# A windowed top-k attention kernel: blocks of 8 heads x 4 queries x 4 streams, and token-wise work at 256 tokens

## What was changed

A block is now 8 heads x 4 queries x 4 streams: each batch row of 2048 tokens is cut into four streams of 512, and a block takes 4 neighbouring queries of each. Its 128 partitions see 3 + 64 = 67 key columns, those of another stream for each quarter of the partitions. Four blocks are a group as before (64 queries, 16 of each stream). A step of the loop is a super-block of four groups (256 tokens), all token-wise work is done once for each, and the value and denominator products of the four groups are issued together. The Relu on distances, the copy of HT and the separate end of a group go; the loop is unrolled in the program.

```diff
-BLK = P // NH
-SPAN = BLK - 1 + WINDOW
+NS = 4
+SLEN = T // NS
+QB = P // (NS * NH)
+SPAN = QB - 1 + WINDOW
 GB = 4
+NU = 4
+SQ = NU * GQ
+TOK = NS * SQ
+SUPERS = B * T // TOK
+GROUPS = SUPERS * NU
...
-            with eng.Fori(LAG, PAIRS - 1) as i:
+            for i in range(SUPERS + LAG):
                 body(i)
...
             def scores(i, u):
-                    t.matmul(pS[u], co("minus_head"), spans, start=True, stop=False)
+                    for s in range(NS):
...
+                        t.matmul(o[s * PQ:(s + 1) * PQ], co("minus_head"), spans, start=False, stop=False)
                     for k in range(GB):
-                        keys = bass.ds(column(i, u) + k * BLK, SPAN)
-                        last = t.matmul(pS[u][:, k], A[:, u, k].rearrange("p h t -> p (h t)"), Q[:, keys],
-                                        start=False, stop=(k == GB - 1))
+                        for s in range(NS):
+                            at = column(i, u) + s * SLEN + k * QB
+                            last = t.matmul(o[s * PQ:(s + 1) * PQ, k], A[:, u % 2, s, k * QB:(k + 1) * QB].rearrange("p t h -> p (t h)"),
+                                            Q[:, at:at + SPAN], start=False, stop=(k == GB - 1))
...
+            def context(i):
+                    need(pe, wt_copied, NU * i + NU)
+                    for s in range(NS):
+                        for e in range(2):
+                            for h in range(4):
+                                t.matmul(pD[h * PQ:(h + 1) * PQ, s * SQ:(s + 1) * SQ], ones[:, e, :],
+                                                WT[:, :, s, :, 2 * h + e], start=(e == 0), stop=(e == 1))
...
-            def positive(n, u):
-                    a.activation(Y[:, u], Y[:, u], ACT.Relu).then_inc(chain, 1)
...
-            def frame(i, u):
-                    g.tensor_copy(HV[:, u], HT[:, bass.ds(column(i, u), P)]).then_inc(frame_copied, 1)
...
             def take8(r, u, between=None):
-                    v.match_replace(R[:, u, k], found[:, k], src[:, u, k], TAKEN).then_inc(marked, 1)
+                    v.match_replace(R[:, u % 2, k], found[:, k], src[:, u % 2, k],
+                                    TAKEN).then_inc(marked if r < ROUNDS - 1 else group_taken, 1)
-            def end_group(n, u):
-                    dve.wait_ge(marked, (u + 1) * GB * ROUNDS)
-                    dve.sem_inc(group_taken)
...
             def body(i):    # PE
-                values(i - 1, 1)
+                n = NU * i
                 scores(i, 1)
-                weights_t(2 * i - 1, 1)
                 normed_t(i - 2)
-                context(i - 1, 1)
+                weights_t(n - 1, 3)
                 feed_forward(i - 2)
-                norms(i)
-                values(i, 0)
-                scores(i + 1, 0)
-                weights_t(2 * i, 0)
-                attention(i - 1)
-                context(i, 0)
+                context(i - 1)
+                scores(i, 2)
+                weights_t(n, 0)
+                norms(i)
+                scores(i, 3)
+                weights_t(n + 1, 1)
+                values(i)
+                attention(i - 1)
+                scores(i + 1, 0)
+                weights_t(n + 2, 2)
```

More of the change, by code:

```diff
@@ L37 @@
 UT = UNIT // P
+UCOL = UNIT // NS
+TILES = B * T // P
 ROUNDS = TOPK // 8
@@ L157, in build @@
[L157 to L166, removed]
+        W = sb("W", [P, SLOTS, P])
+        WT = sb("WT", [P, SLOTS, NS, QB, NH])
@@ new lines, in build @@
+        V = sb("V", [P, NS, 2, P])
+        DEN = sb("DEN", [P, TOK])
+        LD = sb("LD", [P, TOK])
+        RD = sb("RD", [P, TOK])
+        CN = sb("CN", [P, TOK])
+        ND = sb("ND", [P, 2, TOK])
+        two = sb("two", [P, 1])
+        CR = sb("CR", [P, TOK])
+        LQ = sb("LQ", [P, TOK])
+        IQ = sb("IQ", [P, TOK])
+        QH = sb("QH", [P, TOK])
+        G0 = sb("G0", [P, TOK])
+        G = sb("G", [P, TOK])
+        CG = sb("CG", [P, TOK])
+        O = sb("O", [P, TOK])
+        X1 = sb("X1", [P, 2, D])
@@ new lines, in build @@
+        stats2 = sb("stats2", [P, 2, 6])
+        mv2 = sb("mv2", [P, 2, 2])
+        lnv2 = sb("lnv2", [P, 2])
+        rstd2 = sb("rstd2", [P, 2])
+        minus_mean = sb("minus_mean", [P, 2])
+        shift2 = sb("shift2", [P, 2])
+        XN2 = sb("XN2", [P, 2, D])
+        H2 = sb("H2", [P, TOK])
+        OUT = sb("OUT", [P, 2, D])
+        bank = [ctx.enter_context(nc.psum_tensor(f"bank{k}", [P, 512], F32)) for k in range(8)]
+        pS = [bank[v][:, 0:GB * SPAN].rearrange("p (k j) -> p k j", k=GB) for v in range(2)]
@@ L169, in build @@
+        pW = [bank[2 + v][:, :].rearrange("p (k c) -> p k c", k=GB) for v in range(2)]
+        pV = bank[4][:, :]
+        pC = bank[5][:, 0:TOK]
+        pD = bank[5][:, TOK:2 * TOK]
+        pN = bank[6][:, 0:TOK]
+        pH = bank[6][:, TOK:2 * TOK]
+        pA = bank[7][:, 0:2 * D].rearrange("p (c d) -> p c d", c=2)
+        pT = bank[7][:, 2 * D:4 * D]
+        pY = bank[7][:, 2 * D:4 * D].rearrange("p (c d) -> p c d", c=2)
+        pM = [bank[2][:, 16:20], bank[7][:, 0:4]]
         x_loaded = [sem(f"x_loaded{w}") for w in range(B * UNITS)]
@@ L210, in build @@
         dist2_ready = sem("dist2_ready")
-        chain = sem("chain")
+        ln_ready = sem("ln_ready")
         group_taken = sem("group_taken")
@@ L289, in _ @@
             for w in range(B * UNITS):
-                rows = x[w // UNITS, (w % UNITS) * UNIT:(w % UNITS + 1) * UNIT, :]
+                rows = x[w * UNIT:(w + 1) * UNIT, :]
                 sp.dma_start(X[:, w * UT:(w + 1) * UT, :],
@@ L322, in expand @@
             def expand(i, u):
-                n = 2 * i + u
-                if known(n, 2 * PAIRS):
+                n = NU * i + u
+                if known(n, GROUPS):
                     need(pool, scores_ready, n - 1)
[L327 to L330, removed]
@@ L375, in gated, with shift, ahead @@
                     need(pool, att_ready, k)
-                    g.tensor_tensor(O[:], CG[:], Q[:, bass.ds(column(k), P)], ALU.mult).then_inc(o_ready, 1)
+                    g.tensor_tensor(O[:].rearrange("p (s t) -> p s t", s=NS),
+                                    CG[:].rearrange("p (s t) -> p s t", s=NS),
+                                    streams(Q, column(k), SQ), ALU.mult).then_inc(o_ready, 1)
             def hebbian(k):
-                if known(k, PAIRS):
+                if known(k, SUPERS):
                     need(pool, gate_ready, k + 1)
                     need(pool, qh_copied, k + 1)
-                    need(pool, o_ready, k)
+                    need(pool, newton_step, 4 * k)
                     g.tensor_tensor(G[:], G0[:], QH[:], ALU.mult).then_inc(heb_ready, 1)
-            def body(i):
[L386 to L389, removed]
+            def shift(k):
+                if known(k, SUPERS):
+                    need(pool, rstd2_ready, k + 1)
+                    g.tensor_tensor(shift2[:], minus_mean[:], rstd2[:], ALU.mult).then_inc(shift2_ready, 1)
+            def ahead(i, u):
+                if u + 2 < NU:
+                    expand(i, u + 2)
+                else:
+                    expand(i + 1, u + 2 - NU)
+            def body(i):
+                n = NU * i
+                exponent(n - 1, 3)
+                distance(n, 0)
+                ahead(i, 0)
+                if i == 0:
                     for w in range(AHEAD, B * UNITS):
                         squares(w)
-                frame(i, 0)
-                frame(i, 1)
+                exponent(n, 0)
+                distance(n + 1, 1)
+                ahead(i, 1)
                 refined(i - 1)
+                exponent(n + 1, 1)
                 scaled(i - 1)
-                exponent(2 * i, 0)
-                distance(2 * i + 1, 1)
+                distance(n + 2, 2)
                 gated(i - 1)
+                ahead(i, 2)
+                exponent(n + 2, 2)
+                distance(n + 3, 3)
+                ahead(i, 3)
+                shift(i - 1)
                 hebbian(i)
-                expand(i + 1, 1)
             for w in range(AHEAD):
@@ L407, in _ @@
             expand(0, 1)
[L408 removed]
+            run(body)
         @block.scalar
@@ L503, in distance @@
             def distance(n, u):
-                if known(n, 2 * PAIRS):
-                    need(act, chain, 2 * n + 2)
-                    a.activation(Y[:, u], Y[:, u], ACT.Exp, scale=0.5)
+                if known(n, GROUPS):
+                    need(act, ln_ready, n + 1)
+                    a.activation(Y[:, u % 2], Y[:, u % 2], ACT.Exp, scale=0.5)
             def left_out(n, u):
-                if known(n, 2 * PAIRS):
-                    need(act, group_taken, n + 1)
-                    a.activation(U[:, u], R[:, u], ACT.Relu, bias=eps[:, 3:4],
+                if known(n, GROUPS):
+                    need(act, group_taken, GB * (n + 1))
+                    a.activation(U[:, u % 2], R[:, u % 2], ACT.Relu, bias=eps[:, 3:4],
@@ L526, in values @@
```

(221 more changed lines are left out.)

302 lines of the change are left out of this document (124 added, 178 removed).

## What the kernel has to compute

```python
h = layernorm(x) * (1 + ca) + sa
q = relu(einsum('btd,nde->btne', h, enc_q)); v = relu(einsum('btd,nde->btne', h, enc_v))
metric = dynamic_metric(q)                       # one row of 128 for each batch
for head in range(NH):                           # each query sees itself and 63 keys before it
    diff = q_h[:, idx, :] - q_h[:, :, None, :]
    dist = where(mask, sqrt((diff * diff * m_h).sum(-1) + 1e-8), inf)
    topd, top_idx = the 32 smallest of the 64 distances
    infl = exp(-topd); infl /= infl.sum(-1) + 1e-8
    context = infl @ neighbor_v + 0.1 * gate * (q_unit @ (hebb_U[h] @ hebb_V[h]))
    outs.append(q_h * context)
x = x + ga * (stack(outs) @ decoder)
h = layernorm(x) * (1 + cb) + sb
x = x + gb * (real(ifft(fft(h) @ w)) + bias)     # folded into one 128x128 matrix FF and a bias
```

## Where the time went without the edit

| | |
|---|---|
| Time before, median of 3 | 446.18 us (444.94 to 447.09) |
| Span of the profiled execution | 445.1 us |
| DVE busy | 420.2 us, 94%, 3341 instructions |
| PE busy | 344.1 us, 77%, 3706 |
| ACT busy | 344.3 us, 77%, 1081 |
| POOL busy | 273.9 us, 62%, 469 |
| Chain that ended last | DVE 82%, PE 7%, issue 5%, ACT 2%, DMA 2% |

### Profiler output for the unedited kernel

One profiled execution on the slowest core, in us unless ns is written; L12 is line 12 of the kernel. 1 busy time (PEld: TensorE's weight loads), 2 busy tenths in 40 slices (PEclk: granted clock), 3 DMA queues, 4 the chain that ended last, 5 costly groups with the idle time before them and its releaser, 6 DMA issues.

```text
span 445.1 us, 15425 instructions
## 1 busy us (share of the span) xinstructions
PE 344.1 (77%) x3706; PEld 269.5 (61%) x3706; DVE 420.2 (94%) x3341; ACT 344.3 (77%) x1081; POOL 273.9 (62%) x469
## 2 busy tenths in 40 slices
PE   3866968877787878888788787878888788787854
PEld 3534756656666657666566666657666666666643
DVE  4998999999999999999999999999999999999960
ACT  2675767988887878888878787888888878787873
POOL 1245466766666776667667576776667757576641
PEclk9978596999899998989989899998998989898986
DMA  8200000000000000000000000000000000000000
GB/s 269 62 0 3 0 2 9 6 6 6 6 0 6 6 6 6 6 6 6 6 6 6 2 4 6 6 6 6 6 6 6 6 6 6 0 6 6 6 9 12
DMA packets 9420, 5.90 MB, mean 13 GB/s; under 512 B 704, under 2 KB 9024, under 8 KB 9408
## 3 DMA queue, kind: packets, MB, share of 16 engines
q1 hardware_dynamic: 8832, 4.20, 3.4%
q10 hardware_dynamic: 576, 1.58, 1.0%
HBM read 3.67 MB, written 2.10 MB: 13 GB/s over the span
## 4 chain that ended last, share of the span: by engine, by line
DVE 82%; PE 7%; issue 5%; ACT 2%; DMA 2%; POOL 1%; DVEq 1%; SPq 0%; POOLq 0%; ACTq 0%
DVE R L781 43%; DVE top L776 23%; DVE first L776 9%; DMA X<-x 2%; DVE G L805 1%; PE bank L944 1%; PE bank L928 1%; PE bank L923 1%; DVE stats L810 1%; PE bank L891 1%; DVE XN L661 1%; DVE QM L687 1%; PE bank L969 1%; DVE mv L815 0%; DVE CN L798 0%
## 5 line engine op out<-in xcount | busy, mean ns | idle before, releaser
L781 DVE MATCH_REPLACE8 R<-top,R 128x79 f32<-128x79 f32 x768 | 163.9, 225 | 0.0
L776 DVE MAX8 top<-R 128x8 f32<-128x79 f32 x768 | 126.4, 226 | 0.0
L350 POOL TENSOR_TENSOR Y<-Y,U 128x316 f32<-128x316 f32 x64 | 54.6, 853 | 62.5 <-ACT U L513 62.5
L928 PEld LDWEIGHTS bank<-Q,A 128*128 128x128 f32 x512 | 65.8, 197 | 11.7 <-issue 11.7
L329 POOL TENSOR_TENSOR A<-Q,HM 128x512 f32 (+1 forms) x64 | 67.8, 1059 | 3.6 <-DVE HM L680 3.6
L969 PE MATMUL bank<-CO,W 128*128 128x128 f32 x256 | 42.5, 290 | 35.1 <-ACT W L524 35.1
L928 PE MATMUL bank<-Q,A 128*128 (+1 forms) x512 | 66.6, 274 | 0.0
L781 DVE MATCH_VALUE_LOAD R<-top,R 128x8 f32 x768 | 59.9, 78 | 0.0
L513 ACT ACTIVATE U<-R,eps 128x316 f32<-128x316 f32 x64 | 35.4, 553 | 29.0 <-DVEq L791 28.1
L923 PE MATMUL bank<-QM,CO 128*128 (+1 forms) x128 | 52.8, 496 | 5.5 <-POOL A L329 1.9
L781 DVE MATCH_REPLACE8 R<-first,S 128x79 f32<-128x79 f32 x256 | 54.6, 225 | 0.0
(11 more groups left out here) (126 smaller groups left out, 814.1 us busy)
## 6 DMA issues: line engine op xcount, KB each, us to landing
X<-x SPq DMA_DIRECT2D x8, 256.0 KB, 7.7
out<-OUT SPq DMA_DIRECT2D x32, 64.0 KB, 1.5
CO<-consts ACTq DMA_DIRECT2D x1, 591.5 KB, 6.9
WE<-weights ACTq DMA_DIRECT2D x1, 449.0 KB, 4.6
WE<-weights ACTq DMA_DIRECT2D x1, 433.5 KB, 7.7
CO<-consts ACTq DMA_DIRECT2D x1, 64.0 KB, 5.4
```

The source lines that it names most:

```text
L350: g.tensor_tensor(Y[:, u], Y[:, u], U[:, u], ALU.add).then_inc(exponent_ready, 1)
L776: v.max(found[:, k], src[:, u, k]).then_inc(top8_found, 1)
L781: v.match_replace(R[:, u, k], found[:, k], src[:, u, k], TAKEN).then_inc(marked, 1)
L928: last = t.matmul(pS[u][:, k], A[:, u, k].rearrange("p h t -> p (h t)"), Q[:, keys], start=False, stop=(k == GB - 1))
```

## Expected

The prediction took VectorE to bound the kernel, busy 420.2 of 445.1 us. It summed 446.2 - 26 (columns) - 6 (token-wise work and bookkeeping) + 7 (tail) = 421 us, range 411 to 435.

## Timing with the edit

Run time went up by 3.4%.

The kernel became slower: 461.44 us, median of 4 (460.91 to 461.86), where the kernel before took 446.53 us, median of 4. The ratio is 1.0336, with a 95% interval of 1.0317 to 1.0355. The forecast was 421 us.

A forecast was written before the change was run, and what follows sets the result against it.

The forecast's parts named there:

- 26 us for the columns: Search stretch on VectorE: 2048 searches each read 12 columns fewer, at about 1.05 ns each, saving 26 us.
- 6 us for the token-wise work: VectorE token-wise work 16 times at 256 tokens instead of 32 at 128, with less bookkeeping: about 6 us saved.
- the price of 1.05 ns for a column: VectorE searches: cost per column, estimated from 128 columns taking 281 ns and 2 columns 148 ns.
- The start: Before the search stretch: claimed to stay near 35 us.
- The tail: From 430.40 us to the end, 14.7 us: now carries 256 tokens, estimated 7 us longer.
- 64 in place of 16: Tail on TensorE: 64 small matmuls claimed in place of 16, which took 0.75 us.
- near 3 us: TensorE's 256-token context burst: claimed near 3 us, from 16 matmuls in 0.75 us, less than a group of 5.3 us.
- The forecast's own rival: VectorE waits 2 us for third group's scores in 16 super-blocks: 32 us lost, 453 us; chance of slower 0.05.

## Looking back

### Why the forecast of 421 us was wrong

**The main cause.** VectorE stood idle 39 us in the search stretch, some 2.8 us in each of 14 super-blocks of 256 tokens, where the kernel before had 3.2 us idle in all. It waits to normalise the context of the super-block before (the instruction CN). The chain into that instruction became 10.8 us long (4.9 us before, read in the tail), and VectorE asks for it 7.8 us after the end of the super-block. With half of the products issued earlier, behind the third group's transposes, and all else of the change kept, the wait fell from 39 to 4.5 us and the kernel took 422.3 us.

**Why the chain is so long.** Three parts were told apart by runs. First, the products of all four groups are made in one burst at the end, 4.0 us in which nothing else of the chain moves. Second, TensorE was busy only 0.93 of the 3.90 us ahead of the chain, and its granted clock was then 0.50, its level of 1.2 GHz, in the transposes and feed-forward products that precede the burst (0.43 us each for 0.22). Extra products in that gap, whose results were thrown away, brought the clock to 1.00 and the time from 461.4 to 446.3 us, with the burst as long as before; shortening the burst as well gave the other 24 us. Third, the change put the feed-forward of the super-block two back ahead of the burst on TensorE. With the old order put back on TensorE, and ScalarE's copy of the feed-forward's result moved later to match, one run took 442.3 us, with 15.5 us of waiting left at the normalising in the loop and 6.3 us ahead of the layer norm's statistics. These savings overlap and do not add up.

The gap on TensorE does not come from VectorE's wait. It stands ahead of the transposes of the layer norm two back, which are next in TensorE's order; their input comes from ScalarE, where it is queued behind a step that waits for VectorE's last round. TensorE's wait there in the changed kernel, and with the normalising three rounds later, where VectorE did not wait for it in the loop at all (total us, times, longest; L1051 and L1052 are the same transposes):

```profile
PE bank L1051 <- ACT XN L597: 50.0, 16, 4.9
...
PE bank L1052 <- ACT XN L597: 45.8, 16, 4.8
```

The granted clock behind the gap was 0.57 or 0.56 in that kernel's loop too. The Trainium skill, page "TensorE: Matmul & The Clock Gate", section "What's actually happening", says that the array's clock is gated to 1.2 GHz by default and that activity releases it to 2.4. This case's trace agrees, with 0.50 after the gap and 1.00 once it is filled. The same section of the Trainium skill puts the penalty of that ramp, for modeling, at under 1% of a typical kernel's span. Here the low clock came back in every super-block, and filling the gap was worth 15 of 461 us, 3.3%.

**Term by term.** The saving on VectorE, forecast as 26 us for the columns and 6 us for the token-wise work, measured 31.8 us of busy time: right, and with it the price of 1.05 ns for a column, which came from other operations (the search instructions became 11 ns shorter by 12 columns, and a round 0.10 us by eight of them). The start was right (34.0 for 34.7 us). The tail was forecast 7 us longer and is 11.3 us longer. One mis-sized term was the burst: the 0.75 us read from the tail before was the denominator's 8 products alone, which the profile shows as 16 records because each f32 product has two. So "64 in place of 16" was set against a price for 8, and "near 3 us" was 4.0. Some 2 us more come from the feed-forward that now stands in this chain: 2.6 us lie between the last transposes and the burst, where it was 0.67 us before. By stages, the end of the search to CN grew by 5.9 us (4.9 to 10.8), and CN to the end by 5.3 (9.8 to 15.1), where GpSimd's steps take 0.72 us for 0.45 and six feed-forward products of 0.43 us stand for three.

**The step that failed** is the one that left waiting on VectorE out of the sum, which has no term for it: the forecast held the burst against the length of a group ("near 3 us, less than a group of 5.3 us"), and the only wait that it considered was for late scores, with 0.05 for a slower kernel. What VectorE waited for was the normalising, 39 us. The scores were hardly late; first MAX8s waited 0.3 us (9.5 us once the normalising was moved three rounds later and no longer covered for them). What had to be compared was the whole chain from the end of a super-block to the next instruction of VectorE that uses it, with all that stands ahead of the burst in TensorE's order, against the rounds between those two. The forecast's own rival, 2 us for late scores in each of 16 super-blocks and 453 us in all, was near in size but named another wait; the measured 2.8 us on 14, with the longer tail, made 461.

**What is not the cause.** More work on TensorE is not: the run with thrown-away products had TensorE busy 84 of 100 us in mid-kernel, against 73, and was faster. Unrolling is not: the run with halves is unrolled too and executes more instructions (20128 for 16032). Nor is the place of the normalising alone: three rounds later, the kernel took 445.3 us, because 23 us of waiting reappeared at the next uses, ahead of the layer norm's statistics (13.3 us) and first MAX8s (9.5 us).

**What stays open.** The halves together with the later place, or with the feed-forward behind the burst, were not tried, and the times of 422.3 and 442.3 us are of one run each, without an interval.

### What to carry to other kernels

When work is bundled so that it is done half as often, price the loop twice: once by what the busiest engine does, and once by each chain that leaves it and comes back, from the end of one bundle to the instruction that needs its result, with everything queued ahead on the other engines at the clock that they will have. A chain of 10.8 us against a place 7.8 us away lost all of a 32 us saving here. Look also at what stands idle ahead of such a chain: here TensorE had a gap there, and part of the bundle put into it shortened the burst and kept the clock at 1.00 in nine of 14 chains.

### What the runs showed of the hardware that was not expected

Adding products whose results are thrown away made the kernel 15 us faster, by the granted clock alone (0.50 to 1.00 in the stretch that counts). The burst itself gained nothing from the clock: it took 4.0 us at 1.00 in that run and 4.03 us at 0.50 in the run with the products ahead of the feed-forward, while the feed-forward products took 0.22 and 0.43 us at the two levels. What holds the burst is open. The two windows, the run with thrown-away products first (window, length, busy us and instructions of PE, PEld, DVE, ACT and POOL, granted clock, DMA share, GB/s):

```profile
206.40:210.40 4.00, 4.00 (x130) 3.79 (x129) 3.66 (x35) 1.22 (x3) 2.32 (x3) 1.00 0.12 37
```

```profile
109.80:113.83 4.03, 4.03 (x129) 3.84 (x129) 4.03 (x39) 1.31 (x3) 1.86 (x3) 0.50 0.03 6
```

And products of 32 output rows with 32 columns instead of 64 took half the time: 64 records in 1.0 us (199.87 to 200.84), some 15 ns apart, against 64 in 2.0 us. So halving the columns and doubling the count cost TensorE little: two halves of 2.2 us for one burst of 4.0 us.
